# Entry of a cross-attention token loop: bias added in PSUM by VectorE, two weight chunks split another way, one exponential moved

### Which function is being tuned?

```python
def _L0_xattn_ref(q, k, v, mask, Wq, Wk, Wv, Wo, bo):
    qh, kh, vh = heads_split(q @ Wq), heads_split(k @ Wk), heads_split(v @ Wv)
    dots = jnp.einsum('bhid,bhjd->bhij', qh, kh) * scale
    dots = jnp.where(mask[:, None, :, :], mask_value, dots)
    attn = jax.nn.softmax(dots, axis=-1)
    out = jnp.einsum('bhij,bhjd->bhid', attn, vh)
    return out.transpose(0, 2, 1, 3).reshape(b, n, h * d) @ Wo + bo
...
for e in range(e_tot):
    h = jax.nn.silu(x_flat @ ew1[e].T) * (x_flat @ ew3[e].T)
    out = out + cw[:, e:e + 1] * (h @ ew2[e].T)
...
x = x + _L0_xattn_ref(_layernorm(x, axis=-1), ctx_1024, ctx_1024, mask_BxSxS2_bk1, ...)
x = x + _L0_ffn_ref(_layernorm(x, axis=-1), ...)
```

### What was edited?

- The bias is no longer four products with the identity on TensorE. VectorE adds it to 77 rows of the first B bank in PSUM, and ScalarE waits for that before it copies the first pair of banks.
- Expert weight chunks 0 and 1 are split without the scaling pass: ScalarE writes the scaled high half straight from the staging slot, and VectorE, not GpSimd, writes the rest with the scale in the same instruction.
- In step 2 ScalarE runs the exponential of tile 2 ahead of the normalisation of tile 4.
- In `w_high` the wait on the count of scaling passes is lowered by two, since chunks 0 and 1 no longer add to it.

```diff
--- before.py
+++ after.py
         con_in, bc_in, ctx_in, mask_in = (sem(n) for n in ("con_in", "bc_in", "ctx_in", "mask_in"))
         wk_in, wq_in, wv_in = sems("wk_in", 3), sems("wq_in", 4), sems("wv_in", 2)
         wo_in, xall_in, half_mm, bo_in = sems("wo_in", 2), sems("xall_in", 3), sem("half_mm"), sem("bo_in")
+        bias_ok = sem("bias_ok")
         setup = sem("setup")
         cpy = sem("cpy")
         mask_ok = sem("mask_ok")
...
         LAG_OUT, LAG_X1, LAG_XN2, LAG_G = 2, 3, 4, 5
         W_STEP = 2
         W_PRE = 4
+        W_REST = 2
         WARM, WARM_IDS, WARM_HALF, WARM_OUT, WARM_X0 = 30, 28, 18, 6, 4
 
         X_PE = 3
...
                     pe.wait_ge(wo_in[half], 16)
                     pe.wait_ge(v_half[half], PAIRS)
                 even, odd = b_terms(2 * g, 0), b_terms(2 * g + 1, 1)
-                if g == 0:
-                    pe.wait_ge(bo_in, 16)
                 rest = b_terms(2 * g, 1)
                 assert len(even) == len(odd)
                 for i in range(len(even)):
                     end = i == len(even) - 1
-                    more = rest or g == 0
-                    mm = b_product(*even[i], start=(i == 0), stop=(end and not more))
+                    mm = b_product(*even[i], start=(i == 0), stop=(end and not rest))
                     if end:
-                        mm.then_inc(half_mm if more else b_mm, 1)
+                        mm.then_inc(half_mm if rest else b_mm, 1)
                     mm = b_product(*odd[i], start=(i == 0), stop=end)
                     if end:
                         mm.then_inc(b_mm, 1)
-                    if g == 0 and end:
-                        pe.wait_ge(half_mm, 1)
-                        for b in range(B):
-                            mm = pe.matmul(b_bank(0)[0:J, b], con[:, C_ID:C_ID + J], bo_b[:], start=False, stop=(b == B - 1),
-                                           skip_group_check=True)
-                        mm.then_inc(b_mm, 1)
                 if rest:
-                    pe.wait_ge(half_mm, 2)
+                    pe.wait_ge(half_mm, 1)
                     for i in range(len(rest)):
                         mm = b_product(*rest[i], stop=(i == len(rest) - 1))
                     mm.then_inc(b_mm, 1)
...
 
             def b_high(g):
                 act.wait_ge(b_mm, 2 * g + 2)
+                if g == 0:
+                    act.wait_ge(bias_ok, 1)
                 for k in (2 * g, 2 * g + 1):
                     act.activation(b_hi[:, :, B_CHUNKS[k], :], b_bank(k), ACT.Copy, scale=SP_B).then_inc(b_hi_ok, 1)
 
...
 
                 act.wait_ge(w_in[c % SLOTS], c // SLOTS * 16 + 16)
                 act.activation(stage[:, c % SLOTS, :], stage[:, c % SLOTS, :], ACT.Copy, scale=SP_W).then_inc(w_sc_ok, 1)
-                act.wait_ge(w_sc_ok, c + 1)
+                act.wait_ge(w_sc_ok, c + 1 - W_REST)
                 act.activation(w_chunk(c, 0), stage[:, c % SLOTS, :], ACT.Copy).then_inc(w_hi_ok, 1)
 
             def w_direct(c):
...
 
             def step(n):
                 if n == 0:
-                    w_high(0)
+                    w_direct(0)
                     x_high(1)
+                    w_direct(1)
                     b_high(0)
-                    w_high(1)
                     exp(0)
                     normalise(2)
                     b_high(1)
...
                     act.wait_ge(zero_out, 64)
                 if on(n, LAG_G) and n != NT - 1:
                     gate_copy(n - LAG_G)
+                if n == W_STEP:
+                    exp(n)
                 if on(n, -2):
                     normalise(n + 2)
                 if n == NT - 1:
                     w_high(4 * EARLY + 2)
-                if on(n, 0):
+                if on(n, 0) and n != W_STEP:
                     exp(n)
                 if on(n, -2):
                     norm_high(n + 2)
...
                 dve.tensor_copy(vz[rows, m % 3, :, j0:j0 + J],
                                 ps[rows, V_BANKS[m % 3], 0:B * J].rearrange("p (b j) -> p b j", b=B)).then_inc(v_half[1], 1)
 
+            def add_bias():
+
+                dve.wait_ge(bo_in, 16)
+                dve.wait_ge(b_mm, 1)
+                dve.tensor_tensor(b_bank(0)[0:J], b_bank(0)[0:J], bo_b[0:J].unsqueeze(1).to_broadcast([J, B, D]),
+                                  ALU.add).then_inc(bias_ok, 1)
+
             def b_low(g):
                 for k in (2 * g, 2 * g + 1):
                     c = B_CHUNKS[k]
...
 
             def w_rest(c):
 
-                dve.wait_ge(w_lo_ok, c)
+                at_least(dve, w_lo_ok, c)
                 dve.wait_ge(w_hi_ok, c + 1)
                 dve.scalar_tensor_tensor(out=w_chunk(c, 1), in0=stage[:, c % SLOTS, :], scalar=SP_W, in1=w_chunk(c, 0),
                                          op0=ALU.mult, op1=ALU.subtract).then_inc(w_lo_ok, 1)
...
                 if on(n, 1):
                     sums(n - 1)
                 if n == 1:
+                    w_rest(1)
                     b_low(1)
                     b_low(2)
                     dve.wait_ge(xall_in[2], 16)
...
                 if n in (0, 1):
                     x_low(n + 1)
                 if n == 0:
+                    add_bias()
+                    w_rest(0)
                     b_low(0)
                 if n == 1:
                     b_low(3)
...
             def step(n):
                 if on_w(n - 1):
                     w_low(w_at(n - 1) + 1)
-                if n == 0:
-                    w_low(0)
-                    w_low(1)
                 if on(n, 1):
                     norm(n - 1)
                 if n == 1:
+                    pool.wait_ge(w_lo_ok, W_REST)
                     w_low(2)
                     rstd_first(2)
                     w_low(W_PRE - 1)
```

### What did one profiled run look like?

How to read it: one execution, slowest core, us unless ns; L and a number is a source line. 1 busy time by engine, 2 the same in 40 slices (tenths; PEclk the granted TensorE clock), 3 DMA queues, 4 the chain that set the end, 5 groups by cost and what they waited for, 6 DMA issues and landing times.

```text
span 417.4 us, 10090 instructions
## 1 busy us (share of the span) xinstructions
PE 400.7 (96%) x3150; PEld 301.6 (72%) x3150; DVE 276.3 (66%) x668; ACT 253.6 (61%) x444; POOL 253.5 (61%) x214
## 2 busy tenths in 40 slices
PE   8999999999999999899999999999999999999991
PEld 7777676777777777777677777777777777777780
DVE  1777968999999999989889754434444444444330
ACT  3759789999999996735655434444444444444430
POOL 6536789999999999263345543545444444454232
PEclk9999999999999999999999999999999999999996
DMA  7993287777676787247789779999988998889842
GB/s 226 343 359 108 71 217 185 209 202 209 197 200 209 191 216 209 89 126 192 123 146 142 142 132 146 125 146 144 137 140 139 140 142 140 138 141 149 121 65 35
DMA packets 113584, 67.73 MB, mean 162 GB/s; under 512 B 88064, under 2 KB 106880, under 8 KB 113536
## 3 DMA queue, kind: packets, MB, share of 16 engines
q1 hardware_dynamic: 105856, 56.60, 59.8%
q0 software_dynamic: 7680, 10.49, 16.4%
HBM read 36.23 MB, written 9.96 MB: 111 GB/s over the span
## 4 chain that ended last, share of the span: by engine, by line
PE 52%; issue 16%; DMA 13%; DVE 7%; POOL 5%; POOLq 4%; ACT 2%; SPq 1%; DVEq 0%; ACTq 0%
PE ps L847 14%; PE ps L676 10%; PE ps L646 10%; DMA out_rows<-work,idx_all 9%; PE ps L867 6%; PE ps L659 3%; POOL work L1739 3%; POOLq L1748 3%; PE ps L642 2%; DMA w_all<-in_wv 2%; PE ps L583 2%; PE ps L548 1%; PE ps L691 1%; DVE work L1230 1%; DVE work L1221 1%
## 5 line engine op out<-in xcount | busy, mean ns | idle before, releaser
L847 PE MATMUL ps<-w_all,work 128*128 x960 | 150.3, 313 | 0.5 <-DVE work L1477 0.4
L847 PEld LDWEIGHTS ps<-w_all,work 128*128 128x128 f16 x960 | 93.6, 98 | 46.9 <-issue 1.2
L1760 POOL DMA_INDIRECT out_rows<-work,idx_all x40 | 64.2, 1605 | 101.4 <-ACT work L1109 91.8
L1545 DVE SCALAR_TENSOR_TENSOR work<-ps,work 128x352 f32<-128x352 f32 x80 | 41.3, 523 | 66.1 <-PE ps L847 65.9
L867 PE MATMUL ps<-w_all,work 128*128 x681 | 80.8, 273 | 0.1
L867 PEld LDWEIGHTS ps<-w_all,work 128*128 128x128 f16 x681 | 66.3, 98 | 10.8 <-issue 0.4
L1673 POOL TENSOR_TENSOR w_all<-stage,w_all 128x1088 f16<-128x1088 f32 x31 | 70.1, 2260 | 5.5 <-ACT w_all L948 5.5
L1088 ACT ACTIVATE work<-ps 128x352 f32<-128x352 f32 x80 | 36.7, 462 | 50.7 <-PE ps L847 50.7
L1094 ACT ACTIVATE work<-work 128x704 f16<-128x704 f32 x39 | 30.8, 790 | 58.5 <-DVE work L1545 58.5
L1739 POOL DMA_INDIRECT work<-xn_rows,idx_all x40 | 42.6, 1064 | 27.9 <-issue 10.4
L646 PE MATMUL ps<-w_all 128*128 128x462 f16 (+1 forms) x288 | 57.4, 336 | 0.0
(11 more groups left out here) (162 smaller groups left out, 530.5 us busy)
## 6 DMA issues: line engine op xcount, KB each, us to landing
stage<-in_wt SPq DMA_DIRECT2D x36, 544.0 KB, 4.3
work<-in_x SPq DMA_DIRECT2D x30, 128.0 KB, 2.5
out_rows<-work SPq DMA_DIRECT2D x18, 128.0 KB, 2.4
xn_rows<-work SPq DMA_DIRECT2D x18, 128.0 KB, 2.5
w_all<-in_x SPq DMA_DIRECT2D x1, 1536.0 KB, 14.1
work<-work SPq DMA_TRANSPOSE x78, 3.6
w_all<-in_wq SPq DMA_DIRECT2D x4, 256.0 KB, 6.1
w_all<-in_wv SPq DMA_DIRECT2D x2, 512.0 KB, 7.4
```

The source lines that it names most:

```text
L847: mm = pe.matmul(ps[:, c, 0:half], xt[:, t % 2, block, :], weights(wbase + off, half), start=(k == 0 and n == 0), stop=(k == KD - 1 and n ...
L1545: dve.scalar_tensor_tensor(out=sg[:, t % 2, cols], in0=ps[:, 2 + c, 0:HID // 2], scalar=1.0 / SP_W, in1=sg[:, t % 2, cols], op0=ALU.mult, ...
L1760: pool.indirect_dma_start(out=acc, out_offset=bass.IndirectOffsetOnAxis(ap=idx_all[:, t:t + 1], axis=0), in_=yb[:, t % 2], in_offset=None, ...
```

### What were the times without the change?

| | us |
|---|---|
| median of 3 runs | 419.9 (419.73 to 420.04) |
| the profiled execution, its own time | 419.24 |
| span of the profiled execution | 417.4 |
| busy: TensorE / VectorE / ScalarE / GpSimd | 400.7 / 276.3 / 253.6 / 253.5 |
| 22 to 58 us: TensorE / VectorE / ScalarE / GpSimd, of 36.0 | 34.80 / 27.40 / 28.80 / 22.39 |
| 58 to 109.5 us, the same, of 51.5 | 51.29 / 47.87 / 49.33 / 50.43 |

### What did the forecast say?

The prediction took TensorE to set the pace where the change acts. Its terms were 0.6 (bias) + 0.7 (exponential) - 0.4 (given back) = 0.9 us, so 419.0 us, range 417.9 to 420.2.

### Faster or slower?

Run time stayed within half a per cent, down by 0.31%.

The changed kernel takes 418.78 us (median of 22 runs, 417.72 to 422.1) against 420.65 us (22 runs, 419.38 to 422.36) for the kernel before. The ratio is 0.9969 with a 95% interval of 0.9955 to 0.9982: faster by 0.31%, or 1.3 us with an interval of 0.8 to 1.9 us. The medians alone lie 1.9 us apart; the ratio is a separate estimate from the same runs, and the text goes by it. The kernel before had measured 419.9 us when the prediction was made, and 420.65 us beside the changed one.

What follows compares the result with a forecast made beforehand.

Steps and rivals of the forecast that it cites:

- The bias: Near 31 us: TensorE sheds bias products of 1.09 us, a new stall takes about 0.5 us, 0.6 us is left.
- The new split of two chunks: On VectorE ahead of its low half: a 1088-column split costing about 1.3 us, with no gain counted.
- The exponential: Near 58.2 us: moved ahead of the normalisation, it removes TensorE's 0.69 us stall for the residual; counted as 0.7 us.
- The give-back: One tile later: ScalarE waits for a weight chunk whose load moves only some 0.7 us; about 0.4 us is lost.
- Later steps keep the rest: After that next tile: the steps are bound by TensorE and should keep the remaining gain; no further size given.
- The rival: Near 45 us: VectorE's added 3.2 us delays B splits, TensorE waits 1 to 2 us longer; 420.8 us, slower 0.11.

### Why was the prediction right in its time and not in all its terms?

**Outcome and main cause.** The forecast was 419.0 us, 0.9 us faster; measured was 418.78 us, 1.3 us faster (0.8 to 1.9). The main cause is that TensorE lost 1.09 us of bias products, of which 0.50 us was left at the third token tile, and that the early exponential and the new chunk split brought VectorE's results sooner. No single part made it, and the gains overlap. Counted from TensorE's first scores, which start at 22.18 us before and at 22.64 us after, ahead of anything the change touches, the trace of the changed kernel is 0.91 us ahead when the expert tiles start. The bias move alone was 0.29 us ahead there, with the early exponential added it was 0.66, and with the new chunk split as well 0.91. Put on in that order the three parts give 0.29, 0.37 and 0.25 us. In another order the shares differ: on top of bias and chunks the exponential gives 0.16 us, and on top of chunks and exponential the bias gives 0.36, of which only 0.16 us arose in the token loop: the execution with the bias put back lost 0.20 us more in the routing behind the sixteenth tile, where no other one did. What the parts have in common is that in the changed kernel's token loop TensorE was stopped only by VectorE's results: the bias takes work off TensorE itself, the two others bring VectorE's results sooner.

**The bias, forecast 0.6 us of the 1.09.** The step was that TensorE sheds 1.09 us of products and stalls about 0.5 us for the third pair of B banks, because VectorE's addition and a 1088-column split stand ahead of the low halves. The stall came, 0.65 us, and the third tile started 0.50 us earlier. The price of the split was right: 1.28 us against 1.3 (the row it was scaled from, 1.29 us for 1024 columns, gives 1.37). What the step missed is that this stall is not a matter of order, and that the 0.50 us are not the bias's alone. With VectorE's split of chunk 0 placed behind the low halves TensorE waited 0.27 us there and 0.37 us at the next pair of banks, and the third tile started no earlier. With the chunks split as before it waited 0.27 and 0.53 us, since the first exponential came 2.2 us later on ScalarE, counted from the first scores, and VectorE's sums and low halves behind it. So the bias move by itself turned 1.09 us of freed TensorE into 0.29 us.

**The new split of two chunks, for which the forecast had no gain.** The sum counted it only as a cost on VectorE. It also takes two ScalarE passes of 1.1 us away, so that the first exponential and everything behind it come earlier. Without it the lead at the expert tiles was 0.66 us and not 0.91.

**The exponential, forecast 0.7 us.** The step was that with the exponential ahead of a normalisation that waits for its tokens, the 0.69 us stall for the first residual near 58 us goes. It went, and the sums of tile 2 started at 52.92 us and not at 54.63. With the bias moved alone the stall was still 0.67 us, and the early exponential on top of that brought TensorE to the work behind it 0.83 us sooner. On top of the other two parts it brought 0.52 us: with the exponential alone put back the stall was 0.36 us, as the new chunk split had already made the tokens' load and the normalisation behind it earlier.

**The give-back, forecast 0.4 us: this term was mis-sized, it was 0.77.** Counted from the first scores, TensorE came to the work that needs the first residual 1.34 us earlier than before (57.33 - 22.64 against 58.21 - 22.18 us), where the sum had 1.3. At the sixth tile only 0.57 us was left, because it waited 0.67 us for the next residual near 66 us. The forecast let the load of a weight chunk come 0.7 us earlier, and the exponential behind it on ScalarE as well. The chain of work of the changed kernel gives the load, with start and length of each piece:

```profile
51.04 2.22 POOL w_all L1680
...
53.28 5.42 DMA stage<-in_wt
...
58.72 1.12 ACT stage L941
```

The load was issued 0.7 us earlier by this count, as forecast, but ScalarE started the chunk only 0.36 us earlier (58.72 - 22.64 against 58.62 - 22.18). From the end of GpSimd's work to that start it took 5.5 us, and 5.1 in the kernel before. In four kernels with the early exponential it took 5.2 to 5.5 us, in three without it 4.8 to 5.1. The exponential behind the chunk came 0.56 us earlier (61.37 - 22.64 against 61.47 - 22.18), because in the kernel before it had also waited some 0.2 us for the shifted scores; that is the 0.57 us of lead. A likely reason for the longer time of the load is that the transposing DMA of the next tokens also comes earlier, 1.3 us behind this load and not 2.2, and may compete with it; that was not isolated. SyncE's timeline, before and after:

```profile
55.68 1.19 SPq L469 DMA_TRANSPOSE w_all<-work  x1
```

```profile
54.60 1.19 SPq L471 DMA_TRANSPOSE w_all<-work  x1
```

To say that the exponential's place behind that chunk makes the stall would have been wrong as well: with the exponential of tile 3 put ahead of the chunk as well, the high halves of the probabilities came later, the stall grew to 1.15 us, and the kernel measured 421.25 us, a ratio of 1.0022 (0.9998 to 1.0046).

**"Later steps keep the rest" was too little.** The lead grew from 0.57 us at the sixth tile to 0.91 at the sixteenth. It grew so, by 0.28 to 0.34 us, in all four kernels in which the exponential of tile 2 alone was moved; with that exponential put back it fell from 0.81 to 0.71 us, and with the bias moved alone it stayed at 0.30. So the later gain goes with the early exponential: on top of the other two parts that had cost 0.24 us at the sixth tile and gained 0.20 at the sixteenth. The later steps are not bound by TensorE alone: its weight loads still met small waits for the residual, which became fewer. That they make the growth was not isolated. Between 96 and 132 us, the kernel before and then the changed one:

```profile
PEld ps L676 <- DVE work L1240: 0.7, 3, 0.2
```

```profile
PEld ps L684 <- ACT work L976: 0.2, 1, 0.2
PEld ps L669 <- DVE work L1244: 0.2, 1, 0.2
```

So the forecast had 0.6 + 0.7 - 0.4 = 0.9 us, and the trace has 0.50 at the third tile, 0.84 more at the first residual (1.34 - 0.50), 0.77 given back and 0.34 later: 0.91. The give-back was set too low by about 0.4 us and a later gain of 0.34 us was left out; that the two cancel is luck.

**The rival.** The strongest way to a slower kernel was that VectorE's added 3.2 us (0.70 + 1.28 + 1.23 measured) delay the last B splits near 45 us. That wait stayed at 0.46 us in every kernel with the bias on VectorE: in the changed kernel VectorE stood idle for 0.79 us ahead of the low halves before it, so the added work was absorbed there.

**What stays open.** The times say 1.3 us and the traces 0.9. The interval holds both, and the timed ratios of the changed kernel and of those with one part taken out overlap one another. Their centres do not follow the traces: with the exponential put back the ratio is 0.23% above the changed kernel's, with the bias put back 0.30%, about 1.0 and 1.3 us where the traces have 0.16 and 0.36. The times of one kernel fall into groups: with the exponential put back four of twelve lie at 418.1 to 419.0 us and eight at 420.0 to 420.8, and of the changed kernel's 22 seventeen lie at 417.7 to 419.5 us and five at 420.0 to 422.1. Whether the parts change how often an execution is in the upper group is open. How the 1.3 us divides among the three parts is therefore read from single traces, not from the times.

### What carries over to other kernels?

Work taken off the busiest engine is worth what its next wait leaves: follow the waits that end just ahead of it two or three stages on, since a stall that is removed by reordering can stand again at the next use of the same queue, as it did here. Count for the helping engines what a change takes away as well as what it adds; here the two ScalarE passes that fell away paid for VectorE's extra split. For differences of a few tenths of a microsecond, compare traces from the first event behind the noisy loads, and try each part alone, because gains that share a limit do not add up. One trace of each kernel is not enough for the smallest of them: here one execution lost 0.20 us in a stretch that the change does not touch.

### What did the runs show of the hardware?

**VectorE against GpSimd.** GpSimd's multiplication of 1232 columns took 2.25 us in the three kernels in which VectorE reads PSUM beside it, and 3.17 us in all five kernels in which the rest of chunk 1 was on VectorE beside it. The GpSimd timelines of the changed kernel and of the one with the chunks put back:

```profile
33.53 3.17 POOL L1685 TENSOR_TENSOR work<-work 128x1232 f32<-128x1232 f32 x1 [7.63 <-DVE work L1229]
```

```profile
35.83 2.25 POOL L1683 TENSOR_TENSOR work<-work 128x1232 f32<-128x1232 f32 x1 [0.63 <-DVE work L1229]
```

VectorE's split of 1.23 us, which reads two SBUF operands, had started at 33.37 us, 0.16 us ahead. GpSimd's 0.92 us of extra time is most of the 1.07 us in which the two overlapped. The Trainium skill, page "SBUF — State Buffer", section "Who interferes with whom", says that a VectorE instruction with two SBUF inputs contends with a GpSimd instruction that reads SBUF, and that the one that starts first holds the shared ports while the other waits. The trace agrees, with the 0.92 us above. It cost no time here, as GpSimd then stood idle until its next chunk.

**A wait that comes and goes.** The second expert tile waited 1.58 us in the execution with the bias put back, 1.74 in that with the bias alone, 0.42 in that with the split behind the low halves, and at most 0.1 us in the kernels before and after; the program waits there for a transposed tile. TensorE with the bias alone:

```profile
190.99 1.96 PE L840 MATMUL ps<-w_all,work 128*128 x12 [1.74 <-issue]
```

The transposing DMA had been issued at 185.78 us, 5.2 us ahead; in the kernel before it was 3.6 us, from 185.31 to 188.88. That this is its landing time is argued from the program, as the profile names no releaser. Waits of this size that not every execution has may be part of the spread of 417.7 to 422.1 us of one kernel: from the start of the expert tiles to the end of the span the two executions with the long wait took 234.3 and 234.5 us, the other six 232.4 to 233.0.
